# Tile pipelines that turn the next tile ahead of this one's product, and a projection woven two tiles ahead

**Profile.** One profiled execution on the slowest core, in us unless ns is written; L12 is line 12 of the kernel. 1 busy time (PEld: TensorE's weight loads), 2 busy tenths in 40 slices (PEclk: granted clock), 3 DMA queues, 4 the chain that ended last, 5 costly groups with the idle time before them and its releaser, 6 DMA issues. The chain is left out here.

```text
span 4623.1 us, 61255 instructions
## 1 busy us (share of the span) xinstructions
PE 2729.1 (59%) x12706; PEld 2298.9 (50%) x12706; DVE 2198.9 (48%) x8788; ACT 1064.0 (23%) x3826; POOL 2424.0 (52%) x2443
## 2 busy tenths in 40 slices
PE   0158888447999982634994545553425555533584
PEld 0037777327999981524994433443313334322473
DVE  4456666434344443330224357777546676772122
ACT  0001111002222220100110134443414444430231
POOL 2557777746666664013110277777447777732323
PEclk9556666565555555856997567555567776765797
DMA  7433333323323333003454022222214333320444
GB/s 187 99 77 91 92 91 91 99 55 87 82 79 83 78 88 65 0 16 113 151 186 140 18 55 54 46 55 53 42 51 97 99 99 98 98 41 31 135 137 136
DMA packets 256626, 392.53 MB, mean 85 GB/s; under 512 B 94092, under 2 KB 172962, under 8 KB 256512
## 3 DMA queue, kind: packets, MB, share of 16 engines
q0 software_dynamic: 104928, 271.85, 22.8%
q1 hardware_dynamic: 88714, 73.40, 5.4%
q10 hardware_dynamic: 62870, 46.17, 4.0%
HBM read 331.09 MB, written 60.12 MB: 85 GB/s over the span
## 5 line engine op out<-in xcount | busy, mean ns | idle before, releaser
L2141 PE MATMUL g_ps<-g_scaled,ident 128*128 128x132 f32 (+1 forms) x1920 | 601.5, 483 | 689.1 <-ACT g_scaled L2127 689.0
L2141 PEld LDWEIGHTS g_ps<-g_scaled,ident 128*128 128x128 f32 x1920 | 447.5, 287 | 858.6 <-ACT g_scaled L2127 595.0
L794 POOL DMA_INDIRECT sage_rows<-table_y,sage_idx x480 | 493.2, 1027 | 253.4 <-issue 139.9
L794 POOL DMA_INDIRECT sage_rows<-table_x,sage_idx x480 | 502.0, 1046 | 205.6 <-issue 135.6
L2051 POOL DMA_INDIRECT g_rows<-table_g,g_idx x480 | 511.2, 1065 | 183.8 <-issue 145.3
L2051 POOL DMA_INDIRECT g_rows<-table_l,g_idx x480 | 479.7, 999 | 186.7 <-issue 142.3
L2127 ACT ACTIVATE g_scaled<-g_rows,g_weight 128x66 f32<-128x66 f32 (+1 forms) x1920 | 535.1, 361 | 0.1
L1124 PEld LDWEIGHTS qf_y<-mix,qf_featT 128*128 128x128 f32 (+1 forms) x2000 | 448.2, 333 | 0.0
L1124 PE MATMUL qf_y<-mix,qf_featT 128*128 128x33 f32 (+1 forms) x2000 | 435.2, 390 | 0.0
L1042 PE MATMUL kf_m<-pj_v,kf_feat 128*128 128x33 f32 (+1 forms) x2000 | 362.0, 350 | 75.2 <-DVE kf_feat L870 74.8
L1042 PEld LDWEIGHTS kf_m<-pj_v,kf_feat 128*128 128x128 f32 (+1 forms) x2000 | 352.8, 277 | 99.7 <-DVE kf_feat L870 86.8
(11 more groups left out here) (485 smaller groups left out, 3951.4 us busy)
## 6 DMA issues: line engine op xcount, KB each, us to landing
e_wi<-in_L_ffn_w_dram SPq DMA_DIRECT2D x52, 512.0 KB, 4.5
e_xin<-sorted ACTq DMA_DIRECT2D x116, 129.0 KB, 2.1
e_wo<-in_L_ffn_w_dram SPq DMA_DIRECT2D x26, 512.0 KB, 4.2
e_wi<-in_L_ffn_W_dram SPq DMA_DIRECT2D x17, 512.0 KB
e_wo<-in_L_ffn_W_dram SPq DMA_DIRECT2D x17, 512.0 KB, 3.9
sorted<-clear_zero ACTq DMA_DIRECT2D x1, 8448.0 KB
sage_rows<-table_x,sage_idx POOLq DMA_INDIRECT x480
sage_rows<-table_y,sage_idx POOLq DMA_INDIRECT x480, 2.8
```

Source lines behind the costliest of these rows:

```text
L794: nc.gpsimd.indirect_dma_start(rows_[:, q % SAGE_RING, u, :], None, table, bass.IndirectOffsetOnAxis(ap=idx[:, q // 4, k:k + 1], axis=0)). ...
L2141: last = nc.tensor.matmul(ps[k % BANKS][:, 0:W], c.ident[:], scaled[:, k % 2, u, :], start=(u == 0), stop=(u == GROUP - 1))
```

**Starting point.**

- time, median of 3 runs: 4629.51 us (4627.89 to 4645.68)
- profiled execution: 4625.79 us, span 4623.1 us
- busy share of the span: PE 59%, PE weight loads 50%, DVE 48%, ACT 23%, POOL 52%

**Reference program.**

```python
def _sage_conv(x, edge_index, w_l, w_r, b):
    src, dst = (edge_index[0], edge_index[1])
    nbr_sum = jax.ops.segment_sum(x[src], dst, num_segments=n)
    nbr_mean = nbr_sum / jnp.maximum(deg, 1.0)[:, None]
    return nbr_mean @ w_l.T + x @ w_r.T + b
# layer 0, graph: h = relu(_sage_conv(xn, .., w1_l, w1_r, b1)); _sage_conv(h, .., w2_l, w2_r, b2)
# layer 0, attention beside it:
qkv = (x @ Wqkv.T + bqkv)
qn = _normalize(q) * (scale * temperature)
kn = _normalize(k) * scale
kv_mod = jnp.einsum('bhni,bhnj,bhne->bhije', kn, kn, vN)
# joined: x = x + graph + attention @ Wproj.T + bproj
# gates: logits = x @ gate_w + gate_b   (16 experts in layer 0, 8 in layer 1)
# layer 1, graph, twice: xl = x @ Wl; xr = x @ Wr, then attention over the neighbours
```

**Patch.** In `project` the loop's body now has two tiles and the last three of the 25 are unrolled behind it (eleven turns of the loop in place of five). PE turns tile k + 1 before it multiplies tile k; ACT copies tile k + 1 before it takes tile k; DVE fills two tiles ahead of the one that it takes. In the first pass the projection of tile i + 2 is turned, copied and multiplied during tile i (turn ahead of the fourth head, product ahead of the fifth), where that of tile i + 1 was turned ahead of the second and multiplied ahead of the third; DVE takes the product of tile i + 1 at the start of tile i. The second pass has the same work, with two more tiles outside its loop on PE and ACT, and one more iteration outside it on DVE. The diff, cut: most removed lines of `project` are left out, as they stand above.

```diff
@@ -584,87 +578,102 @@
-    rows_ready, turned_s, copied, product, act_done, dve_done, chain = (
-        s(name + "_" + w) for w in ("rows", "turned", "copied", "product", "act", "dve", "chain"))
+    rows_ready, turned_s, copied, product, act_done, dve_done, filling, taking = (
+        s(name + "_" + w) for w in ("rows", "turned", "copied", "product", "act", "dve", "filling", "taking"))
     stored = [s(f"{name}_stored{n}") for n in range(2)]
     padded, aimed = s(name + "_padded"), s(name + "_aimed")
-    steps = [(u, u % 2) for u in range(UN)]
-    made = lambda i, u: i * UN + u + 1 + UN
-    free = lambda i, u: i * UN + u + 1 + UN - back(u, 2, UN)
+    links_fill, links_take = links
+    done = lambda k: k + 1 + 2
     with ExitStack() as x:
         row = x.enter_context(nc.sbuf_tensor(name + "_row", [P, 2, kin * P], F32))
         rowT = x.enter_context(nc.sbuf_tensor(name + "_rowT", [P, 2, kin * P], F32))
-        where = x.enter_context(nc.sbuf_tensor(name + "_where", [P, UN], I32))
+        where = x.enter_context(nc.sbuf_tensor(name + "_where", [P, 2], I32))
         ps_t = x.enter_context(nc.psum_tensor(name + "_ps_t", [P, 2, 512 * -(-kin // 4)], F32))
         ps = [x.enter_context(nc.psum_tensor(f"{name}_ps{n}", [P, 512], F32)) for n in range(2 * len(parts))]
         block = x.enter_context(nc.Block())
         bank = lambda slot: (lambda n: ps[slot * len(parts) + n])
+        def tiles(eng, step):
+
+            with eng.Fori(0, T // 2 - 1) as j:
+                for slot in range(2):
+                    step(2 * j + slot, slot, j, T)
+            for k in range(T // 2 * 2 - 2, T):
+                step(k, k % 2, k // 2, T - 1 - k)
+
         @block.vector
         def _(ve):
-            ve.sem_inc(rows_ready, UN)
...
+            ve.sem_inc(rows_ready, 2)
+            ve.sem_inc(dve_done, 2)
+
+            def put(k, slot):
+                ve.wait_ge(turned_s, done(k) - 2)
+                fill(row[:, slot, :], k, link(ve, filling, k, links_fill)).then_inc(rows_ready, 1)
+
+            def step(k, slot, j, after):
+                if after >= 2:
+                    put(k + 2, slot)
+                ve.wait_ge(product, done(k))
+                lk = link(ve, taking, k, links_take)
+                if store and not take_act:
+                    ve.wait_ge(stored[slot], (j + 1) * 16)
+                    take_dve(k, bank(slot), lk, slot).then_inc(dve_done, 1)
+                else:
+                    take_dve(k, bank(slot), lk).then_inc(dve_done, 1)
+
+            put(0, 0)
+            put(1, 1)
+            tiles(ve, step)
         @block.tensor
         def _(pe):
-            pe.sem_inc(turned_s, UN)
...
+            pe.sem_inc(turned_s, 2)
+            pe.sem_inc(product, 2)
+
+            def turn(k, slot):
+                pe.wait_ge(rows_ready, done(k))
+                pe.wait_ge(copied, done(k) - 2)
+                for b in range(kin):
+                    last = nc.tensor.transpose(ps_t[:, slot, b * P:(b + 1) * P], row[:, slot, b * P:(b + 1) * P], c.ident[:])
+                last.then_inc(turned_s, 1)
+
+            def step(k, slot, j, after):
+                if after >= 1:
+                    turn(k + 1, 1 - slot)
+                pe.wait_ge(copied, done(k))
+                if take_act:
+                    pe.wait_ge(act_done, done(k) - 2)
+                pe.wait_ge(dve_done, done(k) - 2)
+                for m, (col, w) in enumerate(parts):
                     for b in range(kin):
-                        last = nc.tensor.transpose(ps_t[:, slot, b * P:(b + 1) * P], row[:, slot, b * P:(b + 1) * P], c.ident[:])
...
+                        last = nc.tensor.matmul(bank(slot)(m)[:, 0:w], rowT[:, slot, b * P:(b + 1) * P],
+                                                weight[:, b, col:col + w], start=(b == 0), stop=(b == kin - 1))
+                last.then_inc(product, 1)
+
+            turn(0, 0)
+            tiles(pe, step)
         @block.scalar
         def _(ac):
-            ac.sem_inc(copied, UN)
...
+            ac.sem_inc(copied, 2)
+            ac.sem_inc(act_done, 2)
+
+            def copy(k, slot):
+                ac.wait_ge(turned_s, done(k))
+                ac.wait_ge(product, done(k) - 2)
+                nc.scalar.copy(rowT[:, slot, :], ps_t[:, slot, 0:kin * P]).then_inc(copied, 1)
+
+            def step(k, slot, j, after):
+                if after >= 1:
+                    copy(k + 1, 1 - slot)
+                if take_act:
+                    ac.wait_ge(product, done(k))
                     if store:
-                        before, per = uses(u, 2, UN)
...
+                        ac.wait_ge(stored[slot], (j + 1) * 16)
+                    take_act(k, bank(slot), slot).then_inc(act_done, 1)
+
+            copy(0, 0)
+            tiles(ac, step)
         if store:
             @block.gpsimd
@@ -677,16 +686,18 @@
                 pool.wait_ge(padded, 1 + len(low))
                 for slot in range(2):
                     nc.gpsimd.dma_start(dram[ZROW + slot:ZROW + slot + 1, :], pad[:]).then_inc(stored[slot], 16)
-                with pool.Fori(0, T // UN) as i:
...
+
+                def step(k, slot, j, after):
+                    pool.wait_ge(act_done if take_act else dve_done, done(k))
+                    nc.gpsimd.tensor_copy(where[:, slot:slot + 1], tile_col(c.nid, k)).then_inc(aimed, 1)
+                    pool.wait_ge(aimed, k + 1)
+                    settle(pool, c)
+                    nc.gpsimd.indirect_dma_start(dram, bass.IndirectOffsetOnAxis(ap=where[:, slot:slot + 1], axis=0),
+                                                 out[:, slot, :], None).then_inc(stored[slot], 16)
+
+                tiles(pool, step)
                 for slot in range(2):
-                    pool.wait_ge(stored[slot], 16 * (1 + T // UN * uses(slot, 2, UN)[1]))
+                    pool.wait_ge(stored[slot], 16 * (1 + (T + 1 - slot) // 2))
@@ -760,9 +771,11 @@
             n = eng.value_load(c.loops[0:1, 0:1], min_val=FLOOR - 1, max_val=MAX_ITERS)
             for q in range(Q):
                 body(0, q, q // 4, True)
-            with eng.Fori(0, T // 2 - 1) as j:
+            with eng.Fori(0, T // 2 - 2) as j:
                 for q in range(Q):
                     body(j + 1, q, j * 2 + 2 + q // 4, False)
+            for q in range(Q):
+                body(T // 2 - 1, q, T - 3 + q // 4, False)
             for q in range(Q):
                 body(T // 2, q, T - 1 if q < 4 else None, False)
             with eng.Fori(T // 2, n) as j:
@@ -770,12 +783,13 @@
                     body(j + 1, q, None, False, False)
         def beside_loops(eng, body):
-            with eng.Fori(0, T // 2) as j:
+            with eng.Fori(0, T // 2 - 1) as j:
                 for side in range(2):
                     for u in range(2 * H0):
                         body(j * 2 + side, u, side)
-            for u in range(2 * H0):
-                body(T - 1, u, 0)
+            for i in range(T - 3, T):
+                for u in range(2 * H0):
+                    body(i, u, i % 2)
         @block.sync
         def _(sp):
@@ -913,7 +927,9 @@
         v.reciprocal(self.mv[:, :, 1], self.sd[:]).then_inc(self.set_up, 1)
         ve.wait_ge(self.set_up, 2)
         self.fill(ve, 0)
-        for u in range(5, 16, 2):
+        ve.wait_ge(self.turned, 1)
+        self.fill(ve, 1)
+        for u in range(1, 16, 2):
             self.dve(ve, 0, 0, u, used)
@@ -929,29 +945,27 @@
             ve.wait_ge(self.chain, base + n)
 
         if u == 1:
-            ve.wait_ge(self.turned, k)
-            self.fill(ve, k)
-        elif u == 5:
             ve.wait_ge(self.product, k + 1)
             v.tensor_tensor(tile(g.own, k), self.ps_a[:, 0:D], g.bias1[:], ALU.add).then_inc(self.own, 1)
+        elif u == 3:
             if not (isinstance(k, int) and k == 0):
                 ve.wait_ge(used, k * H0)
             v.tensor_tensor(self.v1[:, side, :].rearrange("p (h e) -> p h e", h=H0)[:, :, 0:HD],
                             self.ps_a[:, D:2 * D].rearrange("p (h e) -> p h e", h=H0),
                             g.bias_qkv[:, 2 * D:3 * D].rearrange("p (h e) -> p h e", h=H0), ALU.add).then_inc(self.valued, 1)
-        elif u == 7:
             v.tensor_tensor(tile(g.qk, k), self.ps_b[:], g.bias_qkv[:, 0:2 * D], ALU.add).then_inc(self.added, 1)
-        elif u == 9:
+        elif u == 5:
             ve.wait_ge(self.added, k + 1)
             lk(1, v.tensor_tensor(self.sq[:], tile(g.qk, k), tile(g.qk, k), ALU.mult))
-        elif u == 11:
+        elif u == 7:
             lk(2, v.tensor_reduce(self.ss[:], self.sq[:].rearrange("p (h d) -> p h d", d=HD), AX, ALU.add))
             v.tensor_tensor(self.ss[:], self.ss[:], self.pre[:], ALU.mult).then_inc(self.summed, 1)
-        elif u == 15:
+        elif u == 11:
             ve.wait_ge(self.rooted, k + 1)
             lk(3, v.tensor_scalar(self.ss[:], self.ss[:], NORM_EPS, None, ALU.max))
             lk(4, v.reciprocal(self.ss[:], self.ss[:]))
```

(66 more changed lines are left out.)

**After the run.**

| | before | after |
|---|---|---|
| median | 4637.43 us (4 runs, 4627.89 to 4645.68) | 4439.22 us (4 runs, 4435.46 to 4449.57) |
| profiled span | 4623.1 us | 4440.7 us |
| busy PE / PE loads / DVE / POOL, us | 2729 / 2299 / 2199 / 2424 | 2613 / 2230 / 2203 / 2412 |

What follows compares the result with a forecast made beforehand. Barriers separate the stages, with PE's work bounding join and gates, landings the scatter pipelines, gathers the first pass. Pipelines 87 us plus first pass 15 us: 4629.5 - 102 = 4527 us, range 4485 to 4578.

Steps and rivals of the forecast that it cites:

- the price of a packed tile: Dense pipelines: join tile 3.7 to 3.9 us from PE's 2.86 + 0.82 us; gate tile with PE busy 1.6 us.
- stages stand behind one another, so that each saving reaches the end: Whole kernel: all stages are separated by barriers, so what a stage saves comes off the end; about 102 us.
- the join would take 3.7 to 3.9 us a tile and each gate save about 12 us: Join and two gate projections: join down from 5.2 us a tile, 34 us saved; gates from 2.26 us a tile.
- loop turns every two tiles would cost: Dense pipelines: a loop turn every two tiles was allowed for within the roughly 87 us saved; no separate size.
- two buffers and the landing hold the scatter pipelines near 2.3 us a tile: Three scatter pipelines, at 2.9, 3.0 and 2.6 us a tile: a 2.4 us landing limits savings to 12, 12, 5 us.
- at most 43 us were there in the first pass, and that 15 us would come: First pass: DVE's 7.81 us product wait goes, but gathers and gaps fill some 92%; at most 43 us, 15 counted.
- the second pass would not move: Pass over the second table: it only gets more peeled code; 0 us.
- The rival, a lower granted clock in the join once PE is dense (0.91 to 0.50): Join: 30 us lost instead of 34 won; with loop-turn and unlooped-code costs elsewhere, about 4655 us; chance of slower 0.02.

**Why the forecast had the direction and missed the size.**

The main cause of the gain (198 us between the medians) is that PE no longer stands still while ACT copies a turned tile. With the new pipelines alone the kernel took 4484 us (147 us less than before); with the changed kernel's PE made to turn each tile directly ahead of its own product, it took 4536 us, 97 us more than changed, and its six pipelines 102.5 us more. Filling two tiles ahead in a loop body of two tiles is a further 45.5 us in the pipelines. The other cause is the first pass: 45 us. The step that failed is the price of a packed tile: PE's busy time was taken for its work, 3.7 to 3.9 us in the join, where the tile came to 3.25 us.

- **That stages stand behind one another, so that each saving reaches the end: right.** The stages' changes sum to 178.7 us of the 182.4 us between the spans.

- **That the join would take 3.7 to 3.9 us a tile and each gate save about 12 us: wrong, and the largest miss.** The join came to 3.18 us on average and the gates to 1.18 us, which saved 48.5 + 25.8 + 25.6 = 100 us where 58 us were forecast. The step took PE's busy time as its work: 2.86 us of product plus 0.82 us of turn in the join, 39.5 / 25 = 1.6 us in the gate. But spans of matmuls overlap their neighbours and close up when nothing interrupts them: the gate's same 150 matmuls came to 30.4 us, at a granted clock of 0.50 (the 1.2 GHz level) in both kernels. The timeline of the kernel before had the answer in the weight loads of one undisturbed tile, from the product's first to the turn's last: 3.27 us in the join, 1.15 us in the gate. The steady paces after are 3.25 and 1.19 us. A sum over the stage is no such guide in the join: the loads of the join before add up to 79.4 us, which is 3.18 us a tile and seems to hit the new average, but they hold loads at half clock, and after the change they add up to 73.6 us. The Trainium skill, in "Perfetto Trace Analysis", section "GPSIMD Engine Instruction", cautions for another engine, GpSimd, that profiled durations don't compose and that start-to-start spacing is to be used; the gate's rows here show the same of PE.

- **That loop turns every two tiles would cost: not seen.** The copies of the join start 3.25 us apart whether a loop turn lies between them or not. Rather, the shorter body and rows filled two ahead took away the restart of each group of five: with the turn not ahead, the six pipelines still took 390.9 us where they had taken 436.4 us. In the join before, three of those restarts also ran at a granted clock of 0.50.

- **That two buffers and the landing hold the scatter pipelines near 2.3 us a tile: right for two, too high for one.** They came to 2.24 us (table_y), 2.03 (table_l) and 2.21 (table_g) and saved 48 us where 29 us were forecast. That is partly the sum's own slip: 2.3 us a tile would have given 38 us. In the first and the third, engines wait for a landed scatter in most tiles (total us, times, longest):

```profile
DVE own L1201 <- DMA table_y<-p_yout,p_where: 25.7, 23, 1.9
ACT att L1723 <- DMA table_g<-p_yout,p_where: 27.1, 19, 2.1
```

In the one at 2.03 us GpSimd itself is the limit: 0.18 us for the index, 0.80 us of gap and 0.98 us of scatter are 1.96 us.

```profile
2440.21 0.18 POOL L692 COPY p_where<-nid 128x1 int32 x1
2441.19 0.98 POOL L695 DMA_INDIRECT table_l<-p_yout,p_where  x1 [0.80 <-POOL p_where L692]
```

- **That at most 43 us were there in the first pass, and that 15 us would come: the bound came out by luck, the share was wrong.** The pass gave 45 us. The forecast read a single wait of GpSimd of 1.54 us; over 300 to 832 us GpSimd had 39.7 us of waits on DVE (28 of them, up to 5.9 us); after the change none in the steady part is above its normal 0.30 us. DVE had stood 7.8 us a tile before a product that PE started only behind ten matmuls of a head and then needed 6.3 us for:

```profile
504.39 3.76 PE L979 MATMUL pj_a<-wt,pj_rowT 128*128 128x512 f32 x4
...
507.94 2.77 PE L979 MATMUL pj_b<-wt,pj_rowT 128*128 128x512 f32 x4
```

PE isn't the next bound: it waits for features (69.6 us in 300 to 760 us). The bound of 43 us wasn't firm. It took the gathers' busy time as given, and that depends on DVE: waits gave only some 31 us of the 45, and the other 14 came from gathers that took 1.02 us on average where they had taken 1.05. Doubling the ring of gathered rows in the kernel before gave nothing measurable (ratio 0.9992, 0.998 to 1.0004), with the loads of the index lists, themselves released by DVE, as GpSimd's new wait. That fits DVE's chain as the limit, not the buffers, but doesn't prove it.

- **That the second pass would not move: right**, 737.1 and 737.2 us. Peeled code cost nothing there.

- **The rival, a lower granted clock in the join once PE is dense (0.91 to 0.50): did not happen there.** The clock went to 0.97. In the gates it stayed at 0.50 with PE's loads busy for 29.9 of 33 us.

The lower clock did come elsewhere, and it is most of the one loss: the pass over table_l, whose functions the change doesn't touch, took 14 us longer after (648.6 against 634.5 us). In the middle of that pass PE has 100 small matmuls in a row for which the gathers end up waiting. In the kernel before they ran mostly at full clock, in the one after at 0.50 (the windows of these matmuls, before and then after: length, busy us of each engine, clock):

```profile
2928.00:2940.00 12.00, 12.00 (x103) 12.00 (x102) 0.48 (x2) 2.09 (x9) 9.01 (x10) 0.93 0.22 55
2767.00:2788.00 21.00, 21.00 (x101) 21.00 (x99) 0.48 (x2) 2.07 (x9) 8.99 (x10) 0.50 0.18 36
```

GpSimd's longest wait for ACT behind them went from 9.2 to 20.8 us. All kernels here fall into the same two kinds. With these matmuls at a clock of 0.92 or more the pass took 634.5 us (before), 634.1 us (pipelines alone) and 637.7 us (turn not ahead); with them at 0.50 it took 648.6 us (changed), 645.8 us (ring doubled), and 648.3 and 647.5 us (weave at the old places, and only its fill moved). What decides which clock they get is open. Without it the gain would be some 11 us larger.

**What to carry to other kernels.**

Where an engine turns, waits for a copy and multiplies, put the next tile's turn between; price the pipeline by the spacing within one undisturbed tile (here from the product's first weight load to the turn's last, which gave both new paces to within 4%), not by the sum of busy times. When a stage that wasn't changed changes its time, look at its granted clock first (it explained 11 of 14 us here). When a woven computation stops an engine that feeds others, take its result a full tile later. And when GpSimd issues the gathers, measure any move of DVE's operations, even of 0.4 us: one cost 25 of the first pass's 45 us here, and 33 us of the kernel's time.

**What the runs showed of the hardware.**

A gather on GpSimd's queue took from 0.94 to 2.80 us depending on what DVE was doing, with no wait recorded. With one fill of 0.41 us a tile moved from DVE's step 5 to its step 1, the mean in 300 to 760 us went from 1.02 to 1.09 us and the kernel from 4439 to 4473 us. The 2.80 us gather (at 468.63 us, in the kernel with the weave at its old places) ran while DVE worked almost without a break on operations with two inputs in SBUF; the next, of 0.95 us, ran while DVE made a reduction with one input. It isn't one gather: in the changed kernel DVE's multiplication for the key features, with two inputs in SBUF, covers 43% of the time of the gathers of 1.2 to 1.5 us and 6% of the time of those under 0.96 us.

By the Trainium skill, "SBUF — State Buffer", section "SBUF: two separate sides", DVE and GpSimd share a pair of SBUF ports as an exclusive lock: a DVE operation in a two-port mode holds it, or one with two SBUF inputs where GpSimd's own operation reads SBUF; and while DVE is in such a two-port mode, GpSimd can't write the descriptors of DMAs from its queue. The direction agrees with these traces (0.95 us at 471.74 us, 2.80 us at 468.63 us); no run here isolates the port itself, and why this fill in particular opened a longer run wasn't tried.
